# Graph attention and diffusion: a tile's own stalk rows fetched by SyncE to a fixed place, sums cleared during the sort, first records loaded first

**Profiler page.** How to read it: one execution, slowest core, us unless ns; L and a number is a source line. 1 busy time by engine, 2 the same in 40 slices (tenths; PEclk the granted TensorE clock), 3 DMA queues, 4 the chain that set the end, 5 groups by cost and what they waited for, 6 DMA issues and landing times. The chain is left out here.

```text
span 7603.9 us, 191897 instructions
## 1 busy us (share of the span) xinstructions
PE 6479.2 (85%) x43010; PEld 4790.9 (63%) x43011; DVE 5773.0 (76%) x21621; ACT 4299.1 (57%) x12722; POOL 4702.8 (62%) x4700
## 2 busy tenths in 40 slices
PE   5777777777776999999999999997899999999995
PEld 4565655556555777777777777777455555555553
DVE  9877777777766888888888888887666666666665
ACT  0233333333334666656666666664777777777776
POOL 0477777777774666656666656660666666666661
PEclk7778777777777999999999999996899999999997
DMA  4111111111114556555655655674100010000112
GB/s 150 29 38 38 38 38 38 39 38 38 38 36 128 167 163 169 166 159 166 169 164 165 168 160 165 168 156 86 16 13 14 13 14 14 14 14 13 14 14 70
DMA packets 642670, 627.70 MB, mean 83 GB/s; under 512 B 179097, under 2 KB 558080, under 8 KB 642433
## 3 DMA queue, kind: packets, MB, share of 16 engines
q0 software_dynamic: 203136, 355.24, 19.3%
q1 hardware_dynamic: 411072, 244.55, 11.4%
q10 hardware_dynamic: 28224, 25.70, 1.0%
HBM read 535.05 MB, written 89.91 MB: 82 GB/s over the span
## 5 line engine op out<-in xcount | busy, mean ns | idle before, releaser
L801 POOL DMA_INDIRECT attend_kv<-kv_dram,attend_rec x1664 | 1720.3, 1034 | 1137.5 <-PE attend_sum_ps L1084 632.1
L1453 POOL DMA_INDIRECT diffuse_far<-stalks_dram,diffuse_rec x1456 | 1438.1, 988 | 856.0 <-issue 437.0
L592 POOL DMA_INDIRECT records_dram<-sort_rec,sort_row x1564 | 1540.8, 985 | 524.6 <-issue 467.0
L1582 PE MATMUL diffuse_flow_ps<-diffuse_placed,diffuse_dst_hot 128*128 128x392 f32 x3328 | 1554.9, 575 | 12.5 <-DVE diffuse_placed L1534 11.8
L1084 PE MATMUL attend_sum_ps<-attend_kv,attend_hot 128*128 128x272 f32 x3328 | 1114.9, 421 | 108.2 <-DVE attend_kv L934 93.3
L577 ACT ACTIVATE sort_table<-sort_table_ps 128x98 f32<-128x98 f32 x1568 | 399.6, 255 | 1311.7 <-PE sort_table_ps L536 1226.8
L1534 DVE SCALAR_TENSOR_TENSOR diffuse_placed<-all_row,diffuse_of,diffuse_differs 128x392 f32<-128x392 f32 x1664 | 1017.0, 622 | 0.1
L500 PE MATMUL sort_other_ps<-all_ident,sort_src_f 128*128 128x128 f32 x1568 | 581.6, 371 | 453.0 <-DVE sort_junk_r L459 442.0
L955 DVE TENSOR_TENSOR all_sums<-all_sums,attend_sum_ps 128x272 f32 x1664 | 721.2, 433 | 243.0 <-PE attend_sum_ps L1084 235.0
L539 PE MATMUL sort_first_ps<-sort_table,sort_hot_pT 128*128 128x98 f32 x3136 | 870.1, 368 | 0.0
L539 PEld LDWEIGHTS sort_first_ps<-sort_table,sort_hot_pT 128*128 128x128 f32 x3136 | 636.2, 251 | 112.3 <-issue 29.3
(11 more groups left out here) (232 smaller groups left out, 14543.8 us busy)
## 6 DMA issues: line engine op xcount, KB each, us to landing
attend_q<-queries_dram SPq DMA_DIRECT2D x1664, 64.0 KB
attend_kv<-kv_dram,attend_rec POOLq DMA_INDIRECT x1664
records_dram<-count_blank SPq DMA_DIRECT2D x32, 806.0 KB, 17.8
attend_rec<-records_dram SPq DMA_DIRECT2D x208, 124.0 KB, 3.2
diffuse_rec<-records_dram SPq DMA_DIRECT2D x208, 124.0 KB
records_dram<-sort_rec,sort_row POOLq DMA_INDIRECT x1564
diffuse_far<-stalks_dram,diffuse_rec POOLq DMA_INDIRECT x1456
kv_dram<-sort_kv ACTq DMA_DIRECT2D x98, 192.0 KB
```

The source lines that it names most:

```text
L592: nc.gpsimd.indirect_dma_start(rec_dram[:, :], bass.IndirectOffsetOnAxis(ap=row[0:parts, h, j:j + 1], axis=0), rec[0:parts, h, j], None).t ...
L801: nc.gpsimd.indirect_dma_start(kv[:, turn.slot, t, 0:DH + DIM], None, kv_dram[:, :], bass.IndirectOffsetOnAxis(ap=rec[:, turn.slot, t, DST ...
L1453: nc.gpsimd.indirect_dma_start(far[:, turn.slot, t], None, stalks_dram[:, :], bass.IndirectOffsetOnAxis(ap=rec[:, turn.slot, t, DST:DST + ...
L1582: nc.tensor.matmul(flow_ps[:, :, :], dst_hot[:, turn.slot, t], placed[:, t], start=False, stop=False).then_inc(tile_into, 1)
```

**Starting point.**

| | before |
|---|---|
| time, median of 3 runs | 7616.68 us (7610.0 to 7623.52) |
| the profiled execution, its own time | 7605.62 us |
| its span | 7603.9 us |
| TensorE matmuls busy | 6479.2 us (85%) |
| VectorE busy | 5773.0 us (76%) |
| GpSimd busy | 4702.8 us (62%) |
| ScalarE busy | 4299.1 us (57%) |
| TensorE clock granted, mean of the span | 0.879 |

**Reference program.**

```python
def _L0(x, edge_index, edge_attr, Wqkv, bqkv, Wk_rpe, bk_rpe, Wq_rpe, bq_rpe):   # attention
    qkv = x @ Wqkv + bqkv
    ...
    s, t = (edge_index[0], edge_index[1])
    qe = q[s] * SCALE + (edge_attr @ Wq_rpe + bq_rpe).reshape(e, H, D)
    ke = k[t] + (edge_attr @ Wk_rpe + bk_rpe).reshape(e, H, D)
    attn = _segment_softmax(jnp.einsum('ehd,ehd->eh', qe, ke), s, n)
    return jax.ops.segment_sum((v[t] * attn[..., None]).reshape(e, DIM), s, num_segments=n)

def _L1(x, edge_index, W_r, b_r, W_o, b_o):                                      # diffusion
    x_stalk = x @ W_r + b_r                       # 4 numbers a node
    src, dst = (edge_index[0], edge_index[1])
    diff = x_stalk[dst] - x_stalk[src]
    out = jnp.zeros_like(x_stalk).at[dst].add(diff).at[src].add(-diff)
    return jax.nn.gelu(out @ W_o + b_o, approximate=False)

x = _layernorm(x + _L0(x, edge_index, edge_attr_18, ...))
x = _layernorm(x + _L1(x, edge_index, W_r, b_r, W_o, b_o))
```

**Patch.** In `diffuse` a new tile `own_parts` holds every node's stalk numbers in three bf16 parts, twelve numbers (24 bytes) side by side. SyncE writes it once into the first 24 bytes of each node's row of the DRAM tensor that held the queries, and then, for each group, works out the eight block numbers itself and loads eight pieces [128 x 24 bytes] into `own`, which has three slots. TensorE's near matmuls read `own` at a fixed place in place of `stalk_parts` at a column held in a register. Two pairs of semaphores are merged (`dst_turned` and `dst_copied` into `hot_turned` and `hot_copied`, `far_found` into `row_chosen`), so that ScalarE's copy of the turned source one-hots also waits for the turned destination one-hot, and TensorE's near matmuls wait for the copies of both. `sums` is allocated from the start, and VectorE clears one block's part of it in each of the 98 rounds of the sort, where one clear of the whole stood at the head of the attention stage. There the first two loads of records are issued ahead of the loads of weights and block numbers.

```diff
--- before.py
+++ after.py
@@ -310,7 +310,7 @@
             sp.wait_ge(blocks_out, 16)
 
 
-def sort_and_project(nc, k, c, e, edge_attr, base, rec_dram, x, w, bias_rows, ones_bf, q_dram, kv_dram):
+def sort_and_project(nc, k, c, e, edge_attr, base, rec_dram, x, w, bias_rows, ones_bf, q_dram, kv_dram, sums):
 
 
     attr = k.sb("attr", [P, 2, G, RPE])
@@ -465,6 +465,8 @@
                                 light_p(g + 1, 1 - h, j - 1)
                             elif j in (3, 4):
                                 light_b(g + 1, 1 - h, j - 3)
+                        if h == 0 and j == 0:
+                            nc.vector.tensor_scalar(sums[:, bass.ds(i, 1), :].rearrange("p a (u w) -> p (a u) w", u=4), over(c["zeros"][:, 0:(DIM + H) // 4], 4), 1.0, None, ALU.mult).then_inc(one_set, 1)
                         if not starts:
                             if j == 4:
                                 add_rank(g - 1, 1 - h)
@@ -483,6 +485,7 @@
                     for part in (add_rank, cut_place, middle_part, low_part):
                         part(g, h)
             rounds_ahead(dve, NCH, body)
+            dve.wait_ge(one_set, 3 + NCH)
 
         @block.tensor
         def _(pe):
@@ -746,6 +749,13 @@
     with nc.Block() as block:
         @block.sync
         def _(sp):
+            def load_records(turn):
+
+                need(sp, pair_keyed, 4 * (turn.g - 2))
+                sp.dma_start(rec[:, turn.slot], rec_dram[bass.ds(turn.g * (G * P), G * P), :].rearrange("(p t) w -> p t w", t=G)).then_inc(rec_in[turn.slot], 16)
+
+            load_records(Turn(0, 0))
+            load_records(Turn(0, 1))
             sp.dma_start(tile_block, blocks_dram.rearrange("(a t) -> a t", a=1).to_broadcast([P, TPP * P])).then_inc(blocks_in, 16)
             sp.dma_start(weights[0:RPE, 0:DH], Wq_rpe).then_inc(rpe_in, 16)
             sp.dma_start(weights[0:RPE, DH:], Wk_rpe).then_inc(rpe_in, 16)
@@ -760,11 +770,6 @@
             sp.wait_ge(blocks_in, 16)
             sp.wait_ge(packing, 7)
 
-            def load_records(turn):
-
-                need(sp, pair_keyed, 4 * (turn.g - 2))
-                sp.dma_start(rec[:, turn.slot], rec_dram[bass.ds(turn.g * (G * P), G * P), :].rearrange("(p t) w -> p t w", t=G)).then_inc(rec_in[turn.slot], 16)
-
             def load_queries(turn):
                 block_of = packed_blocks(sp, packed, turn.g)
                 for u in range(G // 2):
@@ -779,8 +784,6 @@
                 load_queries(turn)
                 if inside(2):
                     load_records(turn.after(2))
-            load_records(Turn(0, 0))
-            load_records(Turn(0, 1))
             walk(sp, 0, GROUPS - 1, GROUPS, step)
 
         @block.gpsimd
@@ -832,7 +835,7 @@
             def start_rows(turn):
 
                 if isinstance(turn.g, int) and turn.g == 0:
-                    act.wait_ge(cleared, 9)
+                    act.wait_ge(cleared, 8)
                     act.wait_ge(packing, 10)
                 need(act, fall_ready, turn.g)
                 nc.scalar.activation(drops[:, :, 1:G + 1], over(new_block[:, bass.ds(turn.g * G, G)], H), ACT.Copy).then_inc(rows_ready, 1)
@@ -877,7 +880,6 @@
 
         @block.vector
         def _(dve):
-            nc.vector.memset(sums[:, :, :], 0.0).then_inc(cleared, 1)
             nc.vector.memset(maxima_row[:, :], -FAR).then_inc(cleared, 1)
             nc.vector.memset(drop_row[:, :], -FAR).then_inc(cleared, 1)
             nc.vector.memset(new_block[:, 0:1], 0.0).then_inc(cleared, 1)
@@ -895,7 +897,7 @@
             nc.vector.tensor_copy(split[:, 1], left[:, :]).then_inc(rpe_step, 1)
             dve.wait_ge(rpe_step, 3)
             nc.vector.tensor_tensor(split[:, 2], left[:, :], split[:, 1], ALU.subtract).then_inc(rpe_step, 2)
-            dve.wait_ge(cleared, 9)
+            dve.wait_ge(cleared, 8)
             dve.wait_ge(blocks_in, 16)
 
             fours = tile_block[0:1, 0:ST].rearrange("a (w n) -> a w n", n=4)
@@ -1054,7 +1056,7 @@
 
         @block.tensor
         def _(pe):
-            pe.wait_ge(cleared, 9)
+            pe.wait_ge(cleared, 8)
             pe.wait_ge(rpe_placed, 96)
 
             def turn_hot(turn, z):
@@ -1367,7 +1369,8 @@
                     make_stalks(g - 1)
 
 
-def diffuse(nc, k, c, stalk, stalks_dram, rec_dram, packed, flow):
+def diffuse(nc, k, c, stalk, stalks_dram, rec_dram, own_dram, packed, flow):
+
 
 
 
@@ -1392,6 +1395,8 @@
     opposed = k.sb("opposed", [P, G, STALK])
     zero_mat = k.sb("zero_mat", [P, P])
     dstT = k.sb("dstT", [P, 2, LOOKED, P], BF16)
+    own_parts = k.sb("own_parts", [P, NB, 3 * STALK], BF16)
+    own = k.sb("own", [P, 3, G, 3 * STALK], BF16)
     chosen = k.sb("chosen", [P, LOOKED, STALK, NB])
     placed = k.sb("placed", [P, G, NB, STALK])
     hotT_ps = k.ps("hotT_ps", [P, G, P], BF16)
@@ -1412,11 +1417,9 @@
     dst_step = k.sem("dst_step")
     dst_distance = k.sem("dst_distance")
     dst_hot_ready = k.sem("dst_hot_ready")
-    dst_turned = k.sem("dst_turned")
-    dst_copied = k.sem("dst_copied")
     rows_read = k.sem("rows_read")
     row_chosen = k.sem("row_chosen")
-    far_found = k.sem("far_found")
+    own_in = [k.sem(f"own_in{s}") for s in range(3)]
     near_ready = k.sem("near_ready")
     near_step = k.sem("near_step")
     differ_ready = k.sem("differ_ready")
@@ -1430,6 +1433,15 @@
     with nc.Block() as block:
         @block.sync
         def _(sp):
+            def load_own(turn):
+
+                if not (isinstance(turn.g, int) and turn.g < 3):
+                    sp.wait_ge(near_ready, turn.g - 2)
+                    sp.sem_inc(sp_turn)
+                block_of = packed_blocks(sp, packed, turn.g)
+                for t in range(G):
+                    sp.dma_start(own[:, turn.slot, t].bitcast(F32), own_dram[bass.ds(block_of[t], 1), :, 0:6].rearrange("a p w -> p (a w)")).then_inc(own_in[turn.slot], 16)
+
             def load(turn, inside):
 
                 if not (isinstance(turn.g, int) and turn.g < 3):
@@ -1438,6 +1450,11 @@
                     sp.wait_ge(dst_hot_ready, turn.g - 2)
                     sp.sem_inc(sp_turn)
                 sp.dma_start(rec[:, turn.slot], rec_dram[bass.ds(turn.g * (G * P), G * P), :].rearrange("(p t) w -> p t w", t=G)).then_inc(rec_in[turn.slot], 16)
+                if isinstance(turn.g, int) and turn.g == 0:
+                    sp.wait_ge(cleared, 7)
+                    sp.dma_start(own_dram[:, :, 0:6].rearrange("b p w -> p b w"), own_parts[:, :, :].bitcast(F32)).then_inc(own_in[0], 16)
+                    sp.wait_ge(own_in[0], 16)
+                load_own(turn)
             walk(sp, 0, GROUPS - 1, GROUPS, load)
 
         @block.gpsimd
@@ -1484,9 +1501,8 @@
                     dst_one_hots(then)
                     act.wait_ge(hot_turned, then.g + 1)
                     nc.scalar.activation(hotT[:, then.slot], hotT_ps[:, :, :], ACT.Copy).then_inc(hot_copied, 1)
-                    act.wait_ge(dst_turned, then.g + 1)
                     need(act, rows_read, LOOKED * (then.g - 1))
-                    nc.scalar.activation(dstT[:, then.r % 2], dstT_ps[:, 0:LOOKED], ACT.Copy).then_inc(dst_copied, 1)
+                    nc.scalar.activation(dstT[:, then.r % 2], dstT_ps[:, 0:LOOKED], ACT.Copy).then_inc(hot_copied, 1)
             walk(act, -2, GROUPS - 3, GROUPS, step)
 
         @block.vector
@@ -1501,6 +1517,9 @@
             dve.wait_ge(cleared, 5)
             nc.vector.tensor_tensor(stalk_parts[:, 2], stalk_left[:, :, :], stalk_parts[:, 1], ALU.subtract).then_inc(cleared, 1)
 
+            dve.wait_ge(cleared, 6)
+            nc.vector.tensor_copy(own_parts[:, :, :].rearrange("p b (n s) -> p n s b", n=3), stalk_parts[:, :, :, :]).then_inc(cleared, 1)
+
             def step(turn, inside):
                 g, after, then = turn.g, turn.after(1), turn.after(2)
                 if inside(0):
@@ -1510,7 +1529,7 @@
                     nc.vector.tensor_reduce(near[:, :, :], near_parts.rearrange("p t n s -> p t s n"), AX.X, ALU.add).then_inc(near_step, 1)
                     dve.wait_ge(near_step, g + 1)
                     dve.wait_ge(gathered[turn.slot], 16 * (G - LOOKED) * turn.used)
-                    dve.wait_ge(far_found, g + 1)
+                    dve.wait_ge(row_chosen, (LOOKED + 1) * (g + 1))
                     nc.vector.tensor_tensor(differs[:, turn.slot], far[:, turn.slot], near[:, :, :], ALU.subtract).then_inc(differ_ready, 1)
                 if inside(2):
 
@@ -1554,14 +1573,14 @@
                     if inside(1):
 
                         if t == G - 3:
-                            need(dve, far_found, after.g)
+                            need(dve, row_chosen, (LOOKED + 1) * after.g)
                             for u in range(LOOKED):
                                 dve.wait_ge(rows_read, LOOKED * after.g + u + 1)
                                 nc.vector.scalar_tensor_tensor(chosen[:, u], over(c["row"][:, 0:NB], STALK), of[:, after.slot, u:u + 1],
```

(27 more changed lines are left out.)

**Forecast.** TensorE was taken to set the pace in diffusion, with GpSimd limiting further gain; 94 us less (address work) and 20 less (sums, records), 35 more (own rows) made 79 us less, 7538 us, between 7460 and 7605.

**Outcome.** New time over old: 0.9953, so close to no change.

The change makes the kernel faster, by less than half of what was forecast: 7583.1 us against 7614.6 us, a ratio of 0.9953 with a 95% interval from 0.9934 to 0.9972. That is 31 us less (21 to 50 us by the interval), where 79 us had been predicted; the time is 45 us above the forecast 7538 us. The profiled execution took 7577.62 us, with a span of 7575.8 us.

The account below looks back on a forecast made before the run.

Parts of the forecast that it names:

- the relief: Diffusion, TensorE's near matmuls: taking their address work away saves 0.45 us a group, 94 us less over 208 groups.
- the sum: Whole kernel: 94 and 20 us less, 35 us more, so 79 us less, about 7538 us.
- the forecast's next limit: Diffusion: GpSimd's seven gathers at 0.99 us with 0.30 us gaps make 9.0 us a group, against 10.2 us now.
- The write of the own rows: Start of diffusion: 12,544 pieces of 24 bytes, 30 us at 38 ns a packet; with landing and loads 35 us more.
- The clears and the first records: Sort and head of attention: 20 us less with early record loads; the 98 clears in the sort cost nothing.
- The forecast's strongest danger: Diffusion: SyncE cannot issue nine loads in 10 us; 3.2 us a group more, near 8280 us; slower 0.12.

**Why the prediction was wrong in size.**

**What decided the outcome.** The change also merged semaphores, and the merged waits took back about half of what it had freed. ScalarE's copy of the turned (transposed) source one-hots now also waits for the turn of a destination one-hot, and TensorE's near matmuls, which read a tile's own stalk rows, wait for the copies of both. With these semaphores apart again and all else as changed, the kernel took 7525.5 us, where the changed kernel took 7583.1 us and the kernel before 7614.6 us (7612.1 us in the runs beside it). The 7525.5 us are within 13 us of the forecast 7538 us. The stretch of diffusion from the first near matmul to the last small one was 2129.2 us before, 2081.8 us with the change, and 2030.2 us with the semaphores apart. So the relief was there, and 52 us of it were lost to a part of the change that the prediction gave no price.

**The step that failed** is the sum. It put 0.45 us a group, 94 us over 208 groups, on taking the address work off TensorE, it added the new transfers at 35 us, and it gave the merged waits no term. They cost 52 us. After the change ScalarE's copy of the turned source one-hots waits for the turn of a destination one-hot, and TensorE's near matmuls wait for ScalarE's copy of that turn. While ScalarE was early these waits were free: in the trace before, it stood idle 376 us at this copy. With TensorE relieved it is late, and in the changed kernel all 208 of these copies were released by the destination turn (234 us of waiting, against 127 us for the source turn with the waits apart).

**The relief itself was sized right, for a partly wrong reason.** The kernel before with fixed addresses for the near matmuls and nothing else changed took 98 us less (7514.7 against 7612.6 us); the forecast was 94. But the gain did not come evenly, 0.45 us from each group. Groups at full clock whose neighbours also ran at full clock took 9.70 us (median) before and 9.68 us with the relief alone. At full clock another limit stands right behind the old one: ScalarE's 6.96 us of one-hots, the turn of the destination one-hot, and the 24 small matmuls that add up the sources, after which ScalarE may begin again. In 103 of the 123 groups at full clock the turn began within 0.3 us of ScalarE's last one-hot; before, it had begun 0.70 us (median at full clock) after it. What the turn gained the small matmuls lost: they grew from 1.75 us (mean at full clock) to 2.39 us in those groups, since TensorE comes to them without matmuls queued ahead. The gain came from the groups with the clock at half, which fell from 93 x 10.81 us to 79 x 9.83 us. In 61 of those 79 TensorE came to the turn over 1 us late, and its small matmuls took 1.0 us there in place of 2.39 us. That this made up for the delay is read from these rows and not from a run of its own.

**That this loop then sets the pace** is borne out by the waits and by one run. In the changed kernel's groups at full clock each engine waits for the other: TensorE 0.18 us (median) before the turn, until ScalarE's last one-hot, and ScalarE 1.12 us until the last small matmul. With the small matmuls adding at a fixed address in the changed kernel they took 0.75 us, a group at full clock with full-clock neighbours 9.08 us instead of 9.71 us (medians), and the kernel 7401.3 us. There the group is as long as the forecast's next limit, GpSimd: seven gathers of 1.01 us with gaps of 0.29 us are 9.1 us in that trace. What the small matmuls cost is a cost of addresses too: the same work on TensorE that the change took from the near matmuls still stands at the small ones. The Trainium skill, "Advanced Engine Details and Errata", section "Sequencer and Instruction Queues", says that a sequencer pushes engine instructions into a queue, and reads and queues others while it executes control instructions. By that, address work is hidden behind queued matmuls and shows when the queue is empty; the trace agrees, with 24 small matmuls in 1.0 us (mean, where TensorE came late) and 2.39 us (where it came early and waited).

**The write of the own rows** was priced at 35 us with its landing and the loads, and cost 22 us: from the last matmul of the settling stage to the first near matmul it took 36.2 us, 14.2 us before, and 14.2 us again without write and loads. The forecast put 30 us on the write alone, at 38 ns a packet; it took 19.6 us from its issue to its last semaphore event. By the forecast's own working the packets took 31 ns each (107.8% of 16 engines over 23 us for 12,848 packets).

**The clears and the first records** were priced at 20 us less, with nothing for the clears in the sort. Alone they gave 16 us (7596.2 against 7612.6 us, interval 8 to 26 us). The clears were not free: the last scatter ended 10 us later, 0.09 us a round for a clear of 0.31 us, though VectorE waits 2.1 us for a slot in each half of a round. A wait later in the round did not absorb all of what was put ahead of it.

**The forecast's strongest danger**, that SyncE could not issue nine loads in a group, did not come. SyncE issued the eight small loads in about 5 us, and with the waits apart the stretch from the first near matmul to the last small one was as short with the loads (2030.2 us) as with the relief alone and no loads (2032.6 us).

**The sum by what was measured:** 97 us less from the relief, 52 us back by the merged waits, 22 us more at the start of diffusion and 16 us less from the sums make 39 us less; 31 us were measured, with an interval from 21 to 50 us. Relief, merged waits and start are read from one trace each; the 16 us come from the times, and the traces say about 8.

**What stays open.** Groups at full clock with full-clock neighbours take as long with the waits merged as apart (medians 9.71 us of 8 groups, 9.69 us of 36). This points to the stretches at half clock for the 52 us: 329 us in the changed kernel's stretch from the first near matmul to the last small one, 226 us with the waits apart. How the later copies lead to more time at half clock was not separated, nor which of the merged waits costs how much. An attempt to open the loop by building the destination one-hots first made the kernel slower, 8151 us, because TensorE then waited for the source one-hots (222 us in a thousand); it tells nothing of the first loop. A fourth slot for the source one-hots, which would let ScalarE begin before the small matmuls end, was not tried.

**What to carry to other kernels.**

Price each added wait of a change as you price each removed one, and price it for the schedule after the change: a wait on an engine that idles 376 us at that place costs nothing until the other engine gets faster. Before you multiply a removed stall by the number of rounds, measure the slack of the next loop at full clock (here 0.70 us between ScalarE's last one-hot and TensorE's turn of it before the change, and 0.05 us after). To save semaphores, merge such as are always signalled together, not one early and one late signal on a path that has just become critical.

**What the runs showed of the hardware.**

Matmuls whose address comes from registers run at very different pace, by what is queued ahead of them: 24 small ones took 0.75 us with a fixed address, about 1.0 us with register addresses behind a backlog of matmuls, and 2.39 us where TensorE had just waited for a semaphore.

The granted clock of TensorE went with its waits. From the first near matmul to the last small one it stood at half (1.2 GHz) for 359 us before the change, when TensorE stopped in each group for its addresses, 329 us after it, 226 us with the merged waits apart, and 155 us with fixed addresses for the small matmuls. The Trainium skill, "TensorE: Matmul & The Clock Gate", part 1, says that the throttled state is the default and activity releases it. These four numbers agree with that.

A write of 12,544 pieces of 24 bytes to memory from one issue of SyncE took 19.6 us to its last semaphore event.
